# Zero products on TensorE in three of its pauses, in a one-core perceiver layer

### Which function is being tuned?

```python
def reference(x, ctx, w_qkv, w_dense, W_gate, W_up, W_down):
    n = layernorm(x)
    x = x + softmax(n @ ctx.T) @ ctx                   # 2048 keys, no scale: x1
    n = layernorm(x)                                   # the norm of x1
    q, k, v = split(n @ w_qkv.T)                       # 32 heads, 8 key heads, 128 wide
    x = x + causal_attention(q, k, v) @ w_dense.T      # scale 1/sqrt(128): x2
    n = layernorm(x)                                   # the norm of x2
    return x + (silu(n @ W_gate.T) * (n @ W_up.T)) @ W_down.T   # 1792 wide
```

### Which lines change?

Three further places get products of the same zero tile (128 x 128 by 128 x 512, bf16). Six come behind the last transposes of the start, ahead of the first product with ctx. Six stand between the last product of the cross attention and the transposes of the norm of x1, and one behind these transposes. Nine stand between the last product with `w_dense` and the transposes of the norm of x2, and one behind them. They write PSUM banks 4, 2 and 3, which hold nothing at these moments. No wait is added or taken away.

```diff
-WARM_UP = 7
+WARM_UP, WARM_FIRST, WARM_NORM, WARM_LAST = 7, 6, 6, 9
...
-            def warm_up(n):
+            def warm_up(n, out):
 
                 for _ in range(n):
-                    nc.tensor.matmul(warm_out[:], warm[:, 0:P], warm[:], start=True, stop=True)
+                    nc.tensor.matmul(out[:], warm[:, 0:P], warm[:], start=True, stop=True)
...
             pe.wait_ge(warm_ready, 1)
-            warm_up(WARM_UP)
+            warm_up(WARM_UP, bank[4])
             pe.wait_ge(consts_ready, CONSTS)
             for t in range(TB - 1):
                 transpose_row_tile(t)
             transpose_norm(0)
             transpose_row_tile(TB - 1)
+            warm_up(WARM_FIRST, bank[4])
...
             late_values(NCTX - 1)
+            warm_up(WARM_NORM, bank[2])
             transpose_norm(1)
+            warm_up(1, bank[2])
...
             pe.wait_ge(aT_ready, NQ)
+            warm_up(WARM_LAST, bank[3])
             transpose_norm(2)
+            warm_up(1, bank[3])
```

More of the change, by code:

```diff
@@ L174, in perceiver_layer_kernel @@
         tp_of = [bank[5] if u == TB - 1 else tp[u % TP_BANKS] for u in range(NC)]
-        warm_out = bank[4]
         x_scores = bank[3:3 + NCTX]
```

### What did one profiled run look like?

How to read it: one execution, slowest core, us unless ns; L and a number is a source line. 1 busy time by engine, 2 the same in 40 slices (tenths; PEclk the granted TensorE clock), 3 DMA queues, 4 the chain that set the end, 5 groups by cost and what they waited for, 6 DMA issues and landing times.

```text
span 165.5 us, 2302 instructions
## 1 busy us (share of the span) xinstructions
PE 154.4 (93%) x767; PEld 106.5 (64%) x771; DVE 101.2 (61%) x196; ACT 84.2 (51%) x202; POOL 54.2 (33%) x54
## 2 busy tenths in 40 slices
PE   7969999999599999999999999999999983999993
PEld 2758877447256757766686776667586662345992
DVE  2386869986558495778787869777743235213332
ACT  3165558632206664692937658282847100996320
POOL 5100000769104444374473808356364101000000
PEclk9999999999969999999999999999999999699999
DMA  5999999999999999999999999999999000000001
GB/s 146 330 349 337 224 222 226 224 224 225 225 230 227 242 254 257 263 263 265 253 246 251 244 238 223 117 262 228 269 217 225 1 0 0 0 0 4 0 0 63
DMA packets 66443, 31.34 MB, mean 189 GB/s; under 512 B 23040, under 2 KB 64256, under 8 KB 66432
## 3 DMA queue, kind: packets, MB, share of 16 engines
q1 hardware_dynamic: 66432, 31.20, 90.2%
HBM read 25.43 MB, written 0.26 MB: 155 GB/s over the span
## 4 chain that ended last, share of the span: by engine, by line
PE 82%; issue 7%; DMA 2%; DVE 2%; ACT 2%; POOL 2%; SPq 0%; POOLq 0%; ACTq 0%
PE bank L452 19%; PE bank L603 8%; PE bank L404 7%; PE bank L499 6%; PE bank L468 6%; PE bank L470 6%; PE bank L469 6%; PE bank L547 5%; PE bank L564 3%; PE bank L384 3%; DMA raw<-in_ctx 2%; PE bank L508 2%; PE bank L626 2%; PE bank L624 2%; POOL wt_lo L359 2%
## 5 line engine op out<-in xcount | busy, mean ns | idle before, releaser
L359 POOL TENSOR_TENSOR wt_lo<-turned_split,wt_hi 128x512 fp32r<-128x512 f32 x40 | 50.4, 1279 | 70.0 <-ACT wt_hi L656 69.9
L656 ACT ACTIVATE wt_hi<-turned_split 128x512 fp32r<-128x512 f32 x40 | 24.7, 630 | 1.1 <-DVE turned_split L786 1.1
L452 PE MATMUL bank<-turned_whole,xT_full 128*128 128x512 f32 x48 | 24.6, 632 | 0.3 <-ACT xT_full L693 0.3
L786 DVE STREAM_TRANSPOSE turned_whole<-raw 128x512 f32<-128x512 f32 x34 | 22.6, 681 | 1.9 <-PE bank L452 1.8
L786 DVE STREAM_TRANSPOSE turned_split<-raw 128x512 f32<-128x512 f32 x34 | 22.5, 682 | 0.0
L727 ACT ACTIVATE p_sb<-bank,s_negmax 128x128 f32<-128x128 f32 x32 | 11.3, 365 | 19.7 <-DVE s_negmax L883 19.7
L468 PE MATMUL bank<-wt_hi,xT_hi 128*128 128x512 f32 x34 | 15.7, 462 | 0.0
L452 PE MATMUL bank<-turned_whole,aT_full 128*128 128x512 f32 x28 | 14.1, 592 | 0.0
L603 PE MATMUL bank<-ffn_wt,raw 128*128 128x512 f16 (+1 forms) x64 | 14.0, 378 | 0.2 <-ACT raw L662 0.2
L793 DVE TENSOR_TENSOR wt_lo<-bank,wt_hi 128x512 fp32r<-128x512 f32 x16 | 10.6, 686 | 5.6 <-ACT wt_hi L648 5.6
L470 PE MATMUL bank<-wt_hi,xT_lo 128*128 128x512 f32 x34 | 13.4, 394 | 0.0
(11 more groups left out here) (126 smaller groups left out, 281.6 us busy)
## 6 DMA issues: line engine op xcount, KB each, us to landing
raw<-in_L_attn_w_qkv SPq DMA_DIRECT2D x36, 256.0 KB, 6.6
raw<-in_L_attn_w_dense SPq DMA_DIRECT2D x32, 256.0 KB, 5.5
raw<-in_ctx SPq DMA_DIRECT2D x3, 1024.0 KB, 9.8
ffn_wt<-in_L_attn_w_qkv SPq DMA_DIRECT2D x12, 256.0 KB, 6.9
raw<-in_ctx SPq DMA_DIRECT2D x4, 256.0 KB, 4.1
x_sb<-in_x SPq DMA_DIRECT2D x1, 256.0 KB, 2.8
out<-raw SPq DMA_DIRECT2D x2, 128.0 KB, 1.8
ffn_wt<-in_L_ffn_W_gate SPq DMA_TRANSPOSE x1, 14.1
```

The costliest lines, as they stand in the source:

```text
L359: nc.gpsimd.tensor_tensor(wt_lo[:, n_split[u] % WT_SLOTS, :], turned(u), wt_hi[:, n_split[u] % WT_SLOTS, :].bitcast(F32), ALU.subtract).th ...
L452: nc.tensor.matmul(dst[:], full, turned(u), start=first, stop=False).then_inc(unit_used, 1)
L656: nc.scalar.activation(wt_hi[:, n_split[u] % WT_SLOTS, :], turned(u), ACT.Copy).then_inc(turned_hi_ready, 1)
L786: nc.vector.transpose(turned(u).rearrange("p (j b) -> p j b", b=32), part).then_inc(unit_turned, 1)
```

### How fast was the old version?

| | |
|---|---|
| profiled execution | 167.56 us, span 165.5 us, mean granted clock 0.979 |
| PE busy | 154.4 us, 93% of the span |
| DVE, ACT, POOL busy | 101.2, 84.2, 54.2 us |
| PE in the chain that ended last | 82% |
| granted clock from 42 to 44, 44 to 45, 45 to 48, 48 to 49 us | 1.00, 0.88, 0.50, 0.91 |
| granted clock from 137 to 140, 140 to 141, 141 to 143, 143 to 144 us | 1.00, 0.67, 0.50, 0.63 |
| granted clock from 8 to 12 us | 1.00 |
| DMA | 90.2% of 16 engines' span on its main queue, idle after the weights are in |

### Did it help?

Run time went down by 1.0%.

The changed kernel took 164.63 us, the median of 21 executions (164.13 to 166.18), beside 166.14 us for the kernel before, also 21 (165.76 to 168.14). The ratio is 0.9895, 95% interval 0.9866 to 0.9925: faster, by 1.05%, and outside the range of 162.2 to 164.2 us.

The account below looks back on a forecast made before the run. TensorE was taken to bound the kernel from the first product behind the norm of x1 to the end. The sum 166.12 - 1.91 - 1.55 + 0.1 gave 162.8 us, with a range of 162.2 to 164.2 us.

Parts of the forecast that it names:

- the 3.3 us that was forecast: Whole kernel: the forecast gain, from 166.12 us to 162.8 us, by removing both clock falls, less 0.1 us at the start.
- the base of the sum: Whole kernel: 166.12 us, the time before, from which both clock losses, 1.91 and 1.55 us, were subtracted.
- The term of 1.91 us behind the norm of x1: Behind the norm of x1: four fp32 products take 3.63 us, 1.72 us at full clock, so 1.91 us is saved.
- 1.55 us was forecast: Behind the norm of x2: 32 feed-forward products take 8.45 us where twice 3.45 us would do, saving 1.55 us.
- The second fall: Behind the norm of x2: clock falls to 0.50 about 3.3 us after the pause begins, for some 3.3 us.
- The mechanism: Around both norms: zero products hold the clock and avert falls slowing real products; rival that they don't: 166.4 us, no separate chance.
- The zero products around the norms delay nothing: At both norms: zeros fill 1.3 of 1.7 us and 1.9 of 2.6 us, so the transposes come no later.
- Nothing takes the gain back: Feed-forward part: first transposes could start at about 147.7 us; the VectorE product they need ends at 147.44 us, unmoved.
- The 0.1 us put down for the six at the start: Ahead of the first product: six zero products fill the 1.3 us pause to the brim and may cost 0.1 us.
- no fall follows the pause of 1.3 us ahead of the first product: At the start: no clock fall follows the 1.3 us pause, so the six zero products there give nothing.

### Why was the prediction half right?

**The main cause of the outcome.** The change takes away two falls of TensorE's clock to half speed, but the median execution of the kernel before has only one of them. In 58 further executions of that kernel the mean granted clock was 0.987 to 0.990 (one fall) in 37 and 0.979 or less (two or more) in 21, and never above 0.990. Of the changed kernel 26 of 27 executions ran at 0.997 or more. In a second trace of the kernel before, at a mean clock of 0.990, TensorE still paused 1.67 us ahead of the transposes of the norm of x1, and the clock stayed at 1.00 behind the pause. The fall behind the norm of x2, which is left, costs 1.38 us, close to the 1.5 us that the medians moved. The shortest groups say the same: 20 executions of before with one fall took 165.47 to 166.23 us (median 165.89), 19 of the changed kernel 163.82 to 164.96 us (median 164.51), again 1.38 us apart.

**How far the 1.5 us is luck.** The executions of before come in groups by their falls and by their start, and the median hangs on how many of each are drawn. In the comparison that gave 1.5 us it was 166.14 us, the upper end of the shortest group; over the 58 further executions it is 167.0 us. From the fall that is always there and the one that is there in 21 of 58, the mean should move by 1.38 + 0.36 x 1.68 = 2.0 us (an estimate from these counts and the two costs below). The means moved by 1.7 us in the first comparison (166.68 to 164.94 us) and by 2.6 us in a later one with fewer executions (167.11 to 164.53 us), where the medians lay 3.0 us apart. No comparison of all executions showed the 3.3 us that was forecast.

**The step that failed: the base of the sum.** The prediction read two falls from one profiled execution and took their price, 1.91 and 1.55 us, from the median time of 166.12 us, which gave 162.8 us where 164.63 us was measured. That execution had taken 167.56 us, 1.4 us more than the median, at a mean clock of 0.979. Where a profiled execution stands as far above the median as one of the costs in it, the median may lack that cost, and here it did. The term of 1.91 us behind the norm of x1 had nothing to take away in the median execution: 166.14 less the 1.38 us of the other fall is 164.8 us. From its own base the sum was near: 167.56 - 1.91 - 1.55 + 0.1 = 164.2 us, beside 164.46 us in the profiled execution after.

**Which of the two falls the median lacks.** With zero products around the norm of x1 alone the kernel took 166.05 us, a ratio of 0.998 (0.9944 to 1.0016), and the clock was at 0.990 or less in all 10 executions; its trace has the fall behind the norm of x2, as have the other three traces of kernels without zero products there. With those around the norm of x2 alone it took 165.76 us, a ratio of 0.9913 (0.9868 to 0.9959), and five of 10 executions had no fall left. So the second pause, 2.6 us, was followed by a fall in every execution, as far as the mean clocks tell, and the first, 1.7 us, in a part of them; a thing that was forecast as certain had a share of about 21 in 58 in the kernel before.

**Terms a little too large.** Behind the norm of x1, a loss of 1.91 us was forecast and 1.68 us measured in the traces (the product after the four started at 48.44 us before and at 46.75 us after, the four at 44.81 and 44.80 us). Behind the norm of x2, 1.55 us was forecast and 1.38 us measured (8.45 to 7.07 us). Both forecasts took the full-clock price from a group in the middle of a stream (1.72 and twice 3.45 us), where the first group behind a wait takes 1.96 and 7.07 us at full clock. The second fall was also misplaced: by its clock in windows of 1 us it began 3.0 us after the start of its pause and not 3.3 us (at 140.34 us, the pause from 137.37 us on), and both lasted 3.4 us; the sum does not use these.

**What was right.** The mechanism: with the zero products the clock held (26 of 27 executions at 0.997 or more, beside none of 58), and both stretches carry products on the path. The zero products around the norms delay nothing: the transposes start as each norm ends, with 0.4 and 0.5 us left of 1.7 and 2.6 us. Nothing takes the gain back in the feed-forward part, and the spans differ by 3.1 us, the sum of the two measured terms. The 0.1 us put down for the six at the start was not seen, nor do they give a gain that can be measured: without them the kernel took 164.72 us, with them 164.37 us on the same chip, with ratios to before of 0.9855 (0.98 to 0.991) and 0.9866 (0.9812 to 0.9919).

**What was half right about the start.** The prediction said, from one trace, that no fall follows the pause of 1.3 us ahead of the first product, so that the six products there give nothing. No trace shows a fall behind that pause. But in an execution of the kernel without the six at the start the clock did fall, at 7.7 us and for 6.8 us, behind an earlier pause of 1.64 us in which TensorE waited for ctx. That fall began before the place where the six would have stood (behind the transposes that started at 8.45 us), so it is argued, not shown, that they would not have averted it.

**The place of a fall varies.** The fall behind the norm of x1 began 2.6 us after the start of the pause in one trace of the kernel before, some 3.6 us after it in the trace with zero products around the norm of x2 alone, and not at all in a second trace of the kernel before with the same pause. The Trainium skill, page "TensorE: Matmul & The Clock Gate", Part 1, says that the chip's watch over TensorE's activity runs freely and "doesn't reset when your kernel starts", and that the point at which a kernel's clock rises therefore varies between its runs. The traces agree for the rise, with four transposes at the start in 1.06 us in one and 0.60 us in another, and the three cases just given show the same of the falls.

### What carries over to other kernels?

Before a sum is taken from a profile, set the profiled execution's own time and mean clock beside the median: 167.56 us at 0.979 beside 166.12 us hinted that one of the two falls was not in the typical execution. In this kernel a pause of TensorE had a chance of a fall, not a fixed price; multiply what the fall costs by its share of the executions (here, by the mean clocks, all for 2.6 us and about a third for 1.7 us). Zero products that ended before the awaited data cost nothing. Judge such a change by the clock of each execution and not by the median alone, since the times come in groups.

### What did the runs show that I had not expected?

- The start has two outcomes as well. In one execution of the kernel before, four transposes took 1.06 us where they took 0.60 us in another, and the first product stood at 10.97 us and not 9.71 us. The changed kernel has a second group of executions too, eight of 27, 165.39 to 166.18 us beside 163.82 to 164.96 us; that it is the late rise is likely by its size, but no trace of that group was taken.
- The late rise and the fall behind the norm of x1 seem not to be independent. In the kernel before, 17 executions with one fall took 166.71 to 167.40 us, about 1.1 us above the other 20, which fits the late rise. With both falls such executions would take some 168.7 us (167.0 + 1.7, an estimate), and of the 21 with two falls or more only one, at 169.97 us, took over 168.3 us. This is argued from the times alone, and the two can come together: the trace with zero products around the norm of x2 alone has its first product at 10.96 us and the fall behind the norm of x1.
- The granted clock in the records was 1.00 in both of these starts of the kernel before. The duration of equal instructions shows the lower level there, the clock column does not. The Trainium skill, page "TensorE: Matmul & The Clock Gate", section "Seeing it yourself", warns that trace events of the clock have been observed to be unreliable; here the 1.06 us beside 0.60 us bears it out for the first 10 us.
- A fall can last longer than the 3.4 us of the norms: at the start of one execution the clock was at 0.50 from 8 to 14 us, and the fall lasted 6.8 us. Its mean clock, 0.979, is that of two falls, so the mean alone does not tell one from the other.
- The kernel with the zeros at the start alone had a ratio of 1.0054 (1.0007 to 1.0101), but that ratio leaves out five executions of before with two falls or more and none of this kernel; the means of all are 167.44 and 166.93 us. Seven of its 10 executions had a clock of 0.979 or less, beside 21 of 58. The six products themselves did not delay the first one (9.75 us, beside 9.71 us); whether the second fall is more frequent with them or the ten happened to fall so stays open.
